# GpSimd's causal masks wait for VectorE's last substitution step

### Which function is being tuned?

```python
def step(S, inp):
    q_t, k_t, v_t, b_t = inp
    v_new = (v_t - jnp.einsum('bhd,bhdm->bhm', k_t, S)) * b_t[..., None]
    S = S + jnp.einsum('bhd,bhm->bhdm', k_t, v_new)
    o_t = jnp.einsum('bhd,bhdm->bhm', q_t, S)
    return (S, o_t)
...
S, o = jax.lax.scan(step, S0, (ql, kl, vl, bl))
```

### What does the change do?

One wait is added to POOL's program, between its substitution of image 1 and its masks. `ON_VECTOR[-1]` is image 3, the last that VectorE substitutes, and `2 * STEPS` is the count of its semaphore after its last subtract.

```diff
                     pool.wait_ge(path.s_kkp, NB)
                     nc.gpsimd.memset(inv[1][:, :, :], 0.0).then_inc(s_eye, 1)
+
+            pool.wait_ge(s_inv[ON_VECTOR[-1]], 2 * STEPS)
             for n in range(NB):
                 for i in range(GROUPS):
                     mask(n, i)
```

### Where does the old version spend its time?

How to read it: one execution, slowest core, us unless ns; L and a number is a source line. 1 busy time by engine, 2 the same in 40 slices (tenths; PEclk the granted TensorE clock), 3 DMA queues, 4 the chain that set the end, 5 groups by cost and what they waited for, 6 DMA issues and landing times. The chain is left out here.

```text
span 674.2 us, 8451 instructions; the slowest of 8 cores (671.6 to 674.2 us)
## 1 busy us (share of the span) xinstructions
PE 483.4 (72%) x3300; PEld 350.0 (52%) x3300; DVE 416.4 (62%) x843; ACT 197.0 (29%) x341; POOL 178.7 (26%) x194
## 2 busy tenths in 40 slices
PE   1668769679669668655747305259888699999997
PEld 1334446456446446444423102147677588888886
DVE  6245755656972873879699999994444433334322
ACT  0126016125222511455639501100011321322221
POOL 0201000251325104152478999200000021010100
PEclk9976759689788757866769755777995888999999
DMA  6500001000000000011222105023260000100000
GB/s 156 131 26 23 1 1 48 1 17 1 0 17 1 0 9 8 0 48 31 64 62 52 15 0 124 1 63 95 55 197 1 17 17 0 33 1 16 1 17 16
DMA packets 52440, 23.05 MB, mean 34 GB/s; under 512 B 38943, under 2 KB 50737, under 8 KB 52401
## 3 DMA queue, kind: packets, MB, share of 16 engines
q1 hardware_dynamic: 52180, 22.46, 13.2%
q10 hardware_dynamic: 221, 0.06, 0.1%
HBM read 16.22 MB, written 6.29 MB: 33 GB/s over the span
## 5 line engine op out<-in xcount | busy, mean ns | idle before, releaser
L2190 PE MATMUL m_pH<-lanes_then_lead_in,head_then_expert_weights 128*128 128x256 f32 x256 | 63.9, 395 | 0.0
L2094 DVE SCALAR_TENSOR_TENSOR m_acc<-m_pY,m_gate,m_acc 128x256 f32<-128x256 f32 x56 | 24.5, 480 | 62.2 <-PE m_pY L2199 62.2
L2199 PE MATMUL m_pY<-head_then_expert_weights,m_hid 128*128 128x256 f32 x256 | 61.5, 384 | 0.0
L54 POOL TENSOR_TENSOR idle_pool<-idle_pool 1x1 f32<-1x1 f32 x14 | 5.1, 368 | 209.7 <-DVE ln_mv L791 208.1
L825 DVE TENSOR_TENSOR att<-p_b,causal 128x768 f32<-128x768 f32 x32 | 30.4, 951 | 40.9 <-PE p_b L1197 40.9
L2190 PEld LDWEIGHTS m_pH<-lanes_then_lead_in,head_then_expert_weights 128*128 128x128 f32 x256 | 49.5, 197 | 8.0 <-issue 1.4
L2199 PEld LDWEIGHTS m_pY<-head_then_expert_weights,m_hid 128*128 128x128 f32 x256 | 49.2, 193 | 6.9
L1197 PE MATMUL p_b<-feats 64*128 64x256 f32 (+1 forms) x256 | 42.6, 470 | 13.2 <-DVE att L825 12.8
L2135 ACT ACTIVATE m_hid<-m_pH,m_bi 128x256 f32<-128x256 f32 x64 | 26.8, 470 | 84.9 <-PE m_pH L2190 84.9
L1197 PEld LDWEIGHTS p_b<-feats 64*128 64x128 f32 x256 | 30.9, 261 | 29.3 <-DVE att L825 16.7
L1557 POOL TENSOR_TENSOR d_qk_causal<-d_qk_causal,causal 128x512 f32<-128x512 f32 x32 | 45.0, 1443 | 0.0
(11 more groups left out here) (269 smaller groups left out, 1065.0 us busy)
## 6 DMA issues: line engine op xcount, KB each, us to landing
head_then_expert_weights<-in_w_in SPq DMA_DIRECT2D x1, 2048.0 KB, 11.8
head_then_expert_weights<-in_w_dn SPq DMA_DIRECT2D x1, 2048.0 KB, 17.4
xin<-in_x SPq DMA_DIRECT2D x12, 132.0 KB
xin<-in_x SPq DMA_DIRECT2D x24, 65.0 KB
scr_lanes_k<-d_kk_of_chunks SPq DMA_DIRECT2D x3, 512.0 KB, 2.7
scr_h<-h SPq DMA_DIRECT2D x4, 256.0 KB, 2.1
lanes_then_lead_in<-scr_lanes_k SPq DMA_DIRECT2D x8, 128.0 KB, 3.7
d_inverse_wide<-scr_lanes_y SPq DMA_DIRECT2D x8, 128.0 KB, 3.7
```

The source lines that it names most:

```text
L2190: last = mm(pH[e % 2][:, f, :], wi[:, e, c, f * P:(f + 1) * P], xT[parity][:, c, :], start=(c == 0), stop=(c == CT - 1))
L2199: last = mm(pY[e % 2][:, t, :], hid[:, e % 2, c, t * P:(t + 1) * P], wd[:, e, c, :], start=(c == 0), stop=(c == CT - 1))
```

### How fast was the old version?

| what | before |
|---|---|
| time, median of 3 runs | 674.89 us (674.53 to 688.76) |
| the profiled execution's own time | 675.98 us |
| its span on the slowest core | 674.2 us |
| PE busy | 483.4 us, 72% |
| DVE busy | 416.4 us, 62% |
| ACT busy | 197.0 us, 29% |
| POOL busy | 178.7 us, 26% |

### What did the forecast say?

VectorE's substitution, slowed by POOL's masks, was taken to set the pace while TensorE waits for the inverses. About 33 us saved less a 1 us stall gave 674.9 - 32 = 643 us, range 637 to 652.

### Faster or slower?

Run time went down by 4.9%.

The kernel takes 640.09 us after the change (median; lowest 639.91) against 674.71 us before: 34.6 us less. Of its five executions one was slow, at 662.4 us, and one of the fast ones took 647.4 us, so that the ratio of the fast runs, 0.951 with a 95% interval of 0.943 to 0.960, lies a little above the 0.949 of the medians.

A forecast was written before the change was run, and what follows sets the result against it.

The forecast's parts named there:

- Some 37 steps beside the masks, held up by 0.91 us each, 33 us in all, on the path: VectorE's substitution beside POOL's masks, 380.7 to about 425.7 us: steps take 1.22 us, not 0.31; without masks about 33 us go.
- One microsecond lost because the even heads of the first w come no earlier than VectorE wants them: VectorE's first w, at 406 instead of 438.90 us: its even heads come near 405 to 406, so a 1 us stall.
- The masks beside the scan cost nothing and come in time: Masks moved to 424 to 469 us don't slow the scan's PSUM operations; image 0's are ready 20 us before their reader.
- The strongest way to no gain, masks that hold up PSUM operations as well: In the serial scan some 27 VectorE steps each lose about 1.2 us, giving the 32 us back: 675 us.
- Sum 643 us: Whole kernel: 674.9 us less a net gain of 32 us, range 637 to 652.

### Why was the prediction right, and what it had a little off?

The cause of the 34.6 us, to within a microsecond: while POOL's causal masks ran, a substitution step of VectorE, which has two operands in SBUF, waited for each of them. Between the same two operations VectorE needed 76.5 us before and 42.65 after on one core, 33.9 us less. With the masks left out of the old kernel the time was 641.2 us, and with memsets of 1.38 us, which only write, in the masks' old place 639.2 us: what held VectorE was not POOL's being busy or its writing, which leaves its reading.

- *Some 37 steps beside the masks, held up by 0.91 us each, 33 us in all, on the path.* Right in the mechanism and nearly in the sum, but its two factors are both off and partly make up for each other (they give 33.7, put down as 33). The traces of one core show 34 steps beside the masks, of which 32, one for each mask, were longer than after the change, by 1.07 us on average and 34.1 us in all. The price hangs on the masks, and not on the number of steps: with 8 masks put back beside it the substitution came 8.55 us later, 8 steps were held, and the kernel took 647.6 us. That it can't be cut by making the masks smaller was shown with 64 masks of half the size, which cost 0.53 us each and left the time at 675.2 us.
- *One microsecond lost because the even heads of the first w come no earlier than VectorE wants them.* ScalarE writes the even heads of w, and VectorE adds the odd ones. This step missed on the core that was the slowest, and held on others. On the slowest, core 0, ScalarE had the even heads at 405.22 us and VectorE took w at 405.62, without an idle gap ahead of it: a margin of 0.4 us. But on cores 2, 3, 5 and 7 of the same execution VectorE stood idle for them, for 0.67, 0.90, 1.42 and 0.67 us. The way from the end of image 0's last step to the start of the even heads took 17.75 us on core 0, 18.82 on core 2 and 19.52 on core 5. Most of the difference lies behind TensorE's first matmul on the inverse: from there it took 9.61, 10.30 and 10.93 us. The granted clock of TensorE goes with it: from 386 to 395 us, with TensorE nearly idle, it was 0.50 on all three (1.2 GHz, the lower of its two levels), and from 395 to 405 us 0.83, 0.77 and 0.72. So the stall is real, and that the slowest core was spared it is luck.
- *The masks beside the scan cost nothing and come in time.* Right. The scan's stretch of 43.94 us took 43.84 with 32 masks beside it, and 43.82 with no masks at all. Its operations that read one operand from PSUM kept their 0.69 us. The masks ended at about 463.4 us; image 0's 8, done some 10 us behind the first at 424.1, were first read at 456.1.
- *The strongest way to no gain, masks that hold up PSUM operations as well.* This did not happen, by the same numbers: 43.84 us of scan with the masks, and 0.69 us for its operations.
- *Sum 643 us, measured 640.1.* The 2.9 us between them are the stall, which the slowest core didn't have (1 us), the 33 us that were 33.9, and what the stretch behind the scan gave: 2.7 us on the core compared, against 1.8 us lost ahead of the masks. Why these last two came out so was not tested, and a kernel that gained nothing, the one with the halved masks, had the same 170.2 us behind its scan, so they aren't put down to the change.

The Trainium skill, *SBUF — State Buffer*, section "Who interferes with whom", says that a VectorE instruction with two SBUF inputs contends with a GpSimd instruction that reads SBUF, and not with one that only writes it, and that one with at most one SBUF input, outside the two-port modes, doesn't contend. These traces agree on all three: steps at 1.2 us instead of 0.3 beside the masks, at 0.3 beside the memsets, and PSUM operations at 0.69 us in both places. The same page of the Trainium skill, in "SBUF: two separate sides", calls it a lock held for the whole instruction, not a split of bandwidth. The order of the turns agrees with that, one held step for each mask at either size. The length does so roughly: a step waits 1.07 us for a mask that alone is recorded with 1.30.

### What carries over to other kernels?

When a chain on VectorE of operations with two SBUF operands sets the end, keep GpSimd work that reads SBUF away from it, even where GpSimd looks idle and the work looks free: here each mask of 1.30 us cost VectorE a wait of 1.07 us. Put it beside operations that read PSUM, as long as its readers come late enough. The sign in a profile is steps of very different sizes that take nearly the same time (1.27 us for 31 elements and 1.53 for 255, against 0.20 and 0.59 alone). Cutting the GpSimd work into smaller pieces did not help here.

### What did the runs show of the hardware that was not expected?

Half the size of a mask didn't give VectorE more room. What is lost in all went with the elements that the masks read: 34.1 us for 32 masks of 512, 33.8 us for 64 of 256. The masks are lengthened as well, if by less: whole ones took 1.43 us (median) beside the substitution and 1.30 beside the scan. Half masks were recorded with 0.88 us beside the substitution, against 0.72 for the shortest of them; their length away from it was not measured.

The masks were not the only work of POOL that held VectorE. POOL's own substitution of image 1 does so in both kernels, and no run here moves it. In the changed kernel (core 0) two of VectorE's subtracts, the first beside a memset of 4096 elements on POOL, the second beside POOL's substitution:

```profile
358.33 0.43 DVE L1490 TENSOR_TENSOR lanes_then_lead_in<-lanes_then_lead_in,d_lane_products 128x252 f32<-128x252 f32 x1
...
362.47 0.89 DVE L1490 TENSOR_TENSOR lanes_then_lead_in<-lanes_then_lead_in,d_lane_products 128x240 f32<-128x240 f32 x1
```

The larger one has about the 0.41 us that a subtract of its size takes at 390.00 with POOL idle; the smaller one takes more than twice the 0.40 us of its size at 392.38. Over the 33 steps from 358.79 to 381.16 the excess over the shortest steps of the same sizes behind them adds up to an estimated 11 us.
